# ScalarE's place for the skip copies in the middle stage of a four-layer graph network

**Trace summary.** One profiled execution on the slowest core, in us unless ns is written; L12 is line 12 of the kernel. 1 busy time (PEld: TensorE's weight loads), 2 busy tenths in 40 slices (PEclk: granted clock), 3 DMA queues, 4 the chain that ended last, 5 costly groups with the idle time before them and its releaser, 6 DMA issues. The chain is left out here.

```text
span 1628.1 us, 29026 instructions
## 1 busy us (share of the span) xinstructions
PE 1295.9 (80%) x7410; PEld 1059.6 (65%) x7410; DVE 1227.1 (75%) x3576; ACT 1038.6 (64%) x2427; POOL 1004.7 (62%) x1145
## 2 busy tenths in 40 slices
PE   4576776899999879999999997637877777877395
PEld 3343444688878668998899895326766656666363
DVE  7899996677877655398553114669999999999876
ACT  1577776788888437454277544548787777777144
POOL 4777777777777121445585440577777777777453
PEclk9789887999999999999899997958889988989755
DMA  6344444798975036455355551467777777777311
GB/s 189 120 138 149 151 132 157 256 302 295 295 258 150 27 140 225 163 196 177 133 192 190 184 184 36 147 183 237 239 233 231 233 232 231 233 231 220 121 44 37
DMA packets 107662, 296.85 MB, mean 182 GB/s; under 512 B 22145, under 2 KB 39637, under 8 KB 107388
## 3 DMA queue, kind: packets, MB, share of 16 engines
q1 hardware_dynamic: 49004, 139.91, 26.9%
q0 software_dynamic: 32192, 77.55, 16.5%
q10 hardware_dynamic: 26320, 77.63, 13.1%
HBM read 206.25 MB, written 88.76 MB: 181 GB/s over the span
## 5 line engine op out<-in xcount | busy, mean ns | idle before, releaser
L219 POOL DMA_INDIRECT fr_ring<-table,src_i x392 | 384.7, 981 | 140.1 <-issue 117.6
L1677 POOL DMA_INDIRECT e_kv<-kv_table,src_i x366 | 349.0, 954 | 111.7 <-issue 111.4
L1698 PE MATMUL e_ps_c<-kv_all,e_hot 128*128 128x256 f32 x1300 | 328.7, 419 | 109.5 <-ACT e_kv L1760 90.4
L1698 PEld LDWEIGHTS e_ps_c<-kv_all,e_hot 128*128 128x128 f32 x1300 | 274.3, 213 | 163.8 <-issue 119.1
L914 POOL CAST ly_af<-ly_au 128x640 fp32r<-128x640 uint16 x240 | 163.2, 728 | 126.4 <-DVE ly_part L1319 61.4
L1740 ACT ACTIVATE e_hot<-e_names,e_node_no 128x128 f32<-128x128 f32 x650 | 195.3, 388 | 59.1 <-DVE e_row L1817 59.1
L595 PE MATMUL fe_ps<-fe_space 128*128 128x400 bf16 x591 | 153.9, 409 | 73.7 <-DVE fe_space L686 58.8
L595 PEld LDWEIGHTS fe_ps<-fe_space 128*128 128x128 bf16 x591 | 86.6, 146 | 140.9 <-issue 111.4
L686 DVE TENSOR_SCALAR fe_space<-fe_space,fr_key 128x400 bf16<-128x400 f16 x591 | 162.6, 339 | 3.9 <-PE fe_ps L595 3.0
L980 PE MATMUL ly_ps<-ly_af,ly_x_high 128*128 128x256 f32 (+1 forms) x650 | 161.2, 289 | 2.4 <-POOL ly_af L914 2.4
L980 PE MATMUL ly_ps<-ly_af,ly_x_low 128*128 128x256 f32 (+1 forms) x650 | 157.6, 284 | 0.0
(11 more groups left out here) (416 smaller groups left out, 2776.3 us busy)
## 6 DMA issues: line engine op xcount, KB each, us to landing
ly_au<-edge_counts SPq DMA_DIRECT2D x88, 800.0 KB, 4.6
sums_att<-e_row ACTq DMA_DIRECT2D x56, 532.0 KB, 5.6
q_starts<-fe_space SPq DMA_DIRECT2D x56, 476.0 KB
e_qs<-q_starts SPq DMA_DIRECT2D x56, 476.0 KB, 4.4
fe_edge<-in_edgesT ACTq DMA_DIRECT2D x98, 256.0 KB, 3.7
edge_counts<-fe_space ACTq DMA_DIRECT2D x25, 800.0 KB
fr_ring<-table,src_i POOLq DMA_INDIRECT x392
e_kv<-kv_table,src_i POOLq DMA_INDIRECT x366, 3.7
```

The source lines that it names most:

```text
L219: pool.indirect_dma_start(f.ring[:, n % RB, t, 0:D], None, tab[0][:, :], bass.IndirectOffsetOnAxis(ap=src_i[:, at:at + 1].bitcast(U32), ax ...
L1677: pool.indirect_dma_start(kv[n % KS][:, t, :], None, kv_table[:, :], bass.IndirectOffsetOnAxis(ap=src_i[:, at:at + 1].bitcast(U32), axis=0 ...
L1698: last = nc.tensor.matmul(chosen, hot[k % 2][:, a, :], kv_all[:, a, :], start=(a == 0), stop=(a == NT - 1))
```

**Old kernel.**

| what | value |
|---|---|
| median of 3 runs | 1630.75 us (1628.28 to 1630.95) |
| profiled execution: its own time | 1629.84 us |
| profiled execution: span of the trace | 1628.1 us |
| PE, DVE, ACT, POOL busy over the span | 80%, 75%, 64%, 62% |
| skip copies, first and last start | 1011.0 and 1054.1 us |
| steady step of the middle stage (one skip copy to that of the next pair) | 4.23 us |
| VectorE idle in such a step, before line 1555, until ScalarE's line 1491 | 1.10 us |
| VectorE in such a step, from the start of line 1555 to the end of its last line 1581 | 2.90 us |
| indirect store of q, one every step and tile: spacing when nothing holds it | 1.27 us |

**Task.**

```python
# end of layer 2, h = agg @ W scaled by the in-degrees
mean = jnp.mean(h, axis=0)
var = jnp.mean(jnp.square(h - mean), axis=0)
h = (h - mean) * jax.lax.rsqrt(var + BN_EPS) * gamma + beta
h = jax.nn.relu(h)
norm = jnp.clip(jnp.linalg.norm(h, axis=1, keepdims=True), L2_EPS)
return h / norm
...
x = _layernorm(x + h)
# start of layer 3, on that x
q = jnp.einsum('ni,hid->nhd', x, Wq) + bq
k = jnp.einsum('ni,hid->nhd', x, Wk) + bk
v = jnp.einsum('ni,hid->nhd', x, Wv) + bv
skip = jnp.einsum('ni,hid->nhd', x, Wskip) + bskip
```

**Patch.** The section `skip` of ScalarE gets the lag 6 in place of 5 and stands behind `square` in place of at the end. In a step s ScalarE then does the squares of pair s-1, the skip copies of pair s-6, relu of pair s, and the rest as before. Against the order before, one thing differs: the skip copies of a pair stand behind the squares that followed them, not ahead of them. In steps that have no squares the order is the old one.

```diff
-                        in_steps(0, NG, [(1, square), (0, relu), (2, root), (3, norm), (4, move), (5, skip)])
+                        in_steps(0, NG, [(1, square), (6, skip), (0, relu), (2, root), (3, norm), (4, move)])
```

**Effect.** The kernel needs nearly the same time, 0.4% less.

The changed kernel takes 1625.15 us, the median of 8 runs (1622.87 to 1627.74), against 1631.45 us for the kernel before in runs beside it: a ratio of 0.996 with a 95% interval of 0.9948 to 0.9973. The medians differ by 6.3 us, and the interval stands for 4.4 to 8.5 us less.

A forecast was written before the change was run, and what follows sets the result against it. No engine was taken as full: a ScalarE-VectorE loop set the step of 4.23 us. A new loop through TensorE of 3.6 us saves 0.63 us a step, 8 x 0.63 = 5.0 us, giving 1625.7 us, between 1622.5 and 1629.3.

The forecast's parts named there:

- a loop of ScalarE and VectorE: Step before the change, 4.23 us: ScalarE waits 0.95 us for VectorE's split, then copy, squares, residual, split, next copy.
- a new loop through TensorE: Step after the change: copy to product 0.42 us, products 2.00, transpose 0.38, squares and root 0.76, signal 0.05.
- The mis-sized term: Length of the step after the change, through TensorE: 3.6 us, with products at 2.00 us and transpose at 0.38 us.
- Eight steps: Steps where squares and copies meet, taken from TensorE's 8 waits for the copy: 8 x 0.63 = 5.0 us saved.
- the fill and the drain: Start and finish of the middle stage's pipeline: said to keep their order, with no saving counted there.
- The end of the stage: Last products and stores: said to move by the whole saving, as the indirect stores need only 2.5 us a step.
- The other side: VectorE's split still ends the loop, products start 0.76 us later, 8 steps add 6 us: 1637 us; slower by over 0.2%: 0.06.

**Why the prediction was right, and which of its terms were off.**

**The cause.** The copies moved behind the squares, so ScalarE did 0.77 us of squares and root in time in which it had waited 0.95 us for VectorE, and VectorE got the next residual earlier. The steady step fell from 4.23 to 3.42 us. The middle stage lost 6.5 us (62.2 to 55.7 us) and the whole kernel 6.3 us (1631.45 to 1625.15 us, ratio 0.996).

**What bounded the stage before.** The prediction said that no engine was full and that a loop of ScalarE and VectorE set the step. That was right, and two kernels show it. With a third PSUM buffer for TensorE's product the kernel before stayed where it was (ratio 1.0001, step 4.24 us), so TensorE's 8.4 us of waiting for the copies cost nothing. With only the two readers of that buffer in the other order, so that ScalarE no longer waited for VectorE, the step fell to 3.05 us at the old place of the copies.

**What bounds it after.** The prediction named a new loop through TensorE: copy, products, back transpose, squares, copy. Right: in the trace its parts are 0.40, 1.83, 0.42 and 0.77 us, which sum to the step of 3.42 us. Putting relu in the loop too made the step 3.90 us, and taking one of the two products out of it with a third buffer made it 3.05 us.

**The mis-sized term.** The loop was forecast at 3.6 us and is 3.42. The products were counted as 2.00 us to their modelled end and the transpose with its full 0.38 us behind that, with 0.05 us of signal. In the trace the transpose starts 1.83 us after the first product, before that end, and the squares start 0.42 us after the transpose starts. That is 2.25 us for 2.43. The kernel before already showed the 1.83 us, from the first product at 1028.91 to the transpose at 1030.74 us.

**Eight steps.** The forecast saving was 8 x 0.63 = 5.0 us. Eight is the number of pairs whose copies now stand behind squares, but it was read from the eight times that TensorE waited for the copy, and of these only seven lie in the steady steps; the eighth, 0.24 us, lies in the drain. Nor did eight steps save the same. The forecast gave nothing to the fill and the drain because their order stays. In the traces the first copies came 1.75 us later than before, the next step gave back 1.35 us, five steps gave 0.81 us each, and the three behind them 1.18, 1.21 and 0.44 us: 6.5 us in all. That 8 x 0.81 gives the same sum is chance.

**A term that was missing.** In the kernel before, TensorE's granted clock was 0.50 for the products of one pair near the end of the stage, and VectorE waited 0.67 us for the second of them; after the change it was 1.00 throughout. Some 0.7 us of the 6.5 are an effect of that, by estimate. The forecast had no clock in it.

**How near the number came.** The forecast time of 1625.7 us is 0.55 us from the measured 1625.15. The saving was further off, 5.0 for 6.3 us, but it was taken from 1630.75 us, where the kernel before measured 1631.45 us in the runs beside the changed one. The interval of the whole kernel, 4.4 to 8.5 us, can't tell 5.0 from 6.5; the stage does, in one execution of each kernel.

**The end of the stage.** That the end would move by all of the saving was right: ScalarE's last copy and the end both moved by 6.5 us. It was closer than it was told. With a step of 3.05 us GpSimd's indirect stores held the end: the last copy came 3.2 us earlier still, the end only 1.5 us, and leaving the last four stores out shortened the stage from 54.2 to 51.9 us.

**The other side.** The forecast's way to a slower kernel, products that start later without a shorter loop, is real for another place of the copies. With the later lag alone and the copies at the end of ScalarE's step, the loop through TensorE holds the whole of ScalarE's step, 5.13 us, and the kernel was 1.29% slower. Half of what its stage lost was TensorE's clock, granted at 0.50 through most of its first four steps of 7.15 us; with useless matmuls in TensorE's wait it stayed at 1.00, the step was 5.06 us and the kernel 0.74% slower.

**What to carry to other kernels.**

In a pipeline of several in-order engines, price a step by its closed loops of waits, and count each part from start to start in the trace, not by durations. Then follow the starts pair by pair through fill and drain before multiplying by a number of steps: here the two ends moved the sum by more than a microsecond in both directions. A wait costs only in the loop that sets the step: the same third buffer was worth nothing before the change and 0.37 us a step after it. Where one engine waits for another only because both read one buffer, try the other order of the two readers first; here that took the step to the engines' own work without moving anything, 3.05 us against the 3.42 us of the change.

**What the runs showed of the hardware that was not expected.**

TensorE's granted clock fell to 0.50 in a stage where TensorE still worked in every step: with waits of 2.49 us ahead of each pair's products, the same matmuls were busy for 4.66 us a step in place of 2.43. Eight matmuls of no use in each wait kept it at 1.00 and took 10.4 us off the stage, from 83.1 to 72.7 us. A longer wait of TensorE can therefore cost more than its own length.

The length of the wait alone doesn't tell when this happens. With waits of 0.99 us a step (the change) and of 1.48 us a step (the copies behind relu as well) the clock stayed at 1.00 up to the last product. In the kernel before, with waits of 1.15 us a step, it fell right behind the seventh, 1.26 us long, and stayed at 0.50 until about 1045.2 us, while TensorE worked without a gap; the 128x384 matmuls of one tile were busy for 1.49 us there in place of 0.81. What set these apart wasn't tried.
